# ScalarE's evacuation of every fourth tile, one Relu later in a conv stage

### Which function is being tuned?

```python
h = _act_quant(_bn(x, gamma1, beta1))          # clip to 0..1, 15 levels
wq1 = _weight_quant(w1) * pat1[None, None, :, :]   # pat1: centre and four edges
out = _conv3x3(h, wq1)
out = _act_quant(_bn(out, gamma2, beta2))      # needs mean and variance of all of out
wq2 = _weight_quant(w2) * pat2[None, None, :, :]
out = _conv3x3(out, wq2)
return out + x
```

### What does the change do?

In ScalarE's loop of the first conv's stage, the copy of bank 0's tile q back to X stands behind the Relus of tile q + 3, not of tile q + 2; the tail has one more step for it. The other engines' code is the same.

```diff
                         nc.scalar.activation(hu8[:, j % 4, b, :], X[:, bass.ds(t * TS_ + b, 1), :].rearrange("p a b -> p (a b)"),
                                              ACT.Relu, bias=b1[:, bass.ds(t * TS_ + b, 1)],
                                              scale=a1[:, bass.ds(t * TS_ + b, 1)]).then_inc(s["s_u1"], 1)
-                q = t - 2
-                if live(q, NT) and j == 2:
+                q = t - 3
+                if live(q, NT) and j == 3:
                     act.wait_ge(s["s_conv1"], q + 1)
                     settled(act)
                     nc.scalar.activation(X[:, bass.ds(q * TS_, TS_), :], bank[:, 0, :].rearrange("p (b q) -> p b q", b=TS_),
                                          ACT.Copy).then_inc(s["s_keep"][0], 1)
 
-            pipeline(act, NT, 4, 8, 2, step)
+            pipeline(act, NT, 4, 8, 3, step)
```

### What does the profiler show before the change?

The page is one execution under the profiler, slowest core; times in us unless marked ns, Lnnn a source line. Parts: engine busy times, 40 slices in busy tenths (PEclk is TensorE's granted clock), DMA queues, the critical chain, the costliest instruction groups (busy, mean ns, idle before and its releaser), DMA issues.

```text
span 1718.4 us, 33982 instructions
## 1 busy us (share of the span) xinstructions
PE 1511.8 (88%) x9294; PEld 1105.9 (64%) x9294; DVE 1416.5 (82%) x3542; ACT 1153.3 (67%) x2426; POOL 597.2 (35%) x693
## 2 busy tenths in 40 slices
PE   0068789999799947999999999999999999999994
PEld 0023222222398835888888888888888888888883
DVE  7978787787399945789889889989989989989985
ACT  1068576676576627677777776776776777777763
POOL 3134365675323101233333333333333333333321
PEclk9999675685799978999999999999999999999997
DMA  7900155565747740111221221221121121121122
GB/s 272 302 2 0 56 170 148 169 186 146 243 122 210 183 73 26 39 49 38 49 61 37 47 63 37 45 65 37 40 70 37 40 70 37 38 71 37 38 48 38
DMA packets 112513, 147.60 MB, mean 86 GB/s; under 512 B 7745, under 2 KB 98369, under 8 KB 110930
## 3 DMA queue, kind: packets, MB, share of 16 engines
q1 hardware_dynamic: 87250, 121.86, 21.7%
q0 software_dynamic: 25216, 25.17, 10.6%
HBM read 78.13 MB, written 68.88 MB: 86 GB/s over the span
## 4 chain that ended last, share of the span: by engine, by line
PE 30%; DVE 24%; issue 14%; POOL 10%; ACT 5%; DMA 2%; POOLq 1%; DVEq 1%; ACTq 0%; SPq 0%
PE bank L1153 10%; PE bank L1219 4%; PE bank L1199 4%; POOL x L407 3%; DVE X L917 3%; POOL whi L985 3%; ACT X L1026 3%; POOL ra L397 2%; PE bank L805 2%; DVE X L1366 2%; PE bank L1168 2%; DVE X L1338 2%; DVE X L1350 2%; PE bank L1178 2%; PE bank L1182 2%
## 5 line engine op out<-in xcount | busy, mean ns | idle before, releaser
L1153 PE MATMUL bank<-X 128*128 128x240 f16 (+1 forms) x5184 | 619.0, 273 | 4.2 <-ACT X L1016 3.5
L1153 PEld LDWEIGHTS bank<-X 128*128 128x128 f16 x5184 | 508.7, 99 | 77.3 <-issue 3.7
L991 POOL TENSOR_TENSOR X<-X 128x512 f16<-128x512 f32 x96 | 139.7, 1469 | 305.1 <-ACT X L1016 305.1
L494 PE MATMUL bank<-hbf,whi 128*128 128x480 bf16 (+2 forms) x640 | 195.8, 447 | 36.1 <-POOL hbf L377 18.8
L1026 ACT ACTIVATE X<-bank,X 128x256 f32<-128x256 f32 x256 | 118.0, 472 | 93.0 <-DVE X L1278 92.9
L494 PEld LDWEIGHTS bank<-hbf,whi 128*128 128x128 bf16 x640 | 68.3, 118 | 128.7 <-issue 69.2
L1278 DVE TENSOR_REDUCE X<-bank 128x2 f32<-128x512 f32 x128 | 85.5, 684 | 60.8 <-PE bank L1199 60.8
L1219 PE MATMUL bank<-X 128*128 128x256 f32 x512 | 124.3, 387 | 1.0 <-ACT X L1042 1.0
L1034 ACT ACTIVATE X<-X 128x256 f32<-128x256 f32 x256 | 109.1, 505 | 19.5 <-DVE X L1285 19.5
L1199 PE MATMUL bank<-X 128*128 128x256 f32 x512 | 121.4, 380 | 0.3 <-DVE X L1241 0.3
L970 POOL TENSOR_TENSOR X<-X,neghalf 128x4 f32<-128x4 f32 x32 | 48.7, 1522 | 186.2 <-DVE X L1246 186.2
(11 more groups left out here) (217 smaller groups left out, 3155.7 us busy)
## 6 DMA issues: line engine op xcount, KB each, us to landing
X<-in_x SPq DMA_DIRECT2D x32, 512.0 KB, 6.3
xin<-in_x SPq DMA_DIRECT2D x64, 256.0 KB, 2.8
x_scratch<-x SPq DMA_DIRECT2D x64, 256.0 KB, 2.0
xin<-x_scratch SPq DMA_DIRECT2D x32, 512.0 KB, 5.0
out<-x SPq DMA_DIRECT2D x32, 512.0 KB, 4.2
out<-wbuf POOLq DMA_DIRECT2D x32, 512.0 KB, 6.1
X<-in_band SPq DMA_DIRECT2D x8, 1536.0 KB, 9.6
xm_scratch<-xms SPq DMA_DIRECT2D x64, 128.0 KB, 2.4
```

The source lines that it names most:

```text
L494: ins = nc.tensor.matmul(o[:, :, yo, xo], w[:, n, tap, :], r[:, :, yi, xi], start=opens, stop=closes and tap == which[-1], skip_group_chec ...
L991: pool.tensor_tensor(vlo[:, r, n].rearrange("p k e x -> p (k e x)"), vf[:, n].rearrange("p k e x -> p (k e x)"), vhi[:, r, n].rearrange("p ...
L1153: ins = nc.tensor.matmul(o[:, :, xo], w[:, 3 * g + tap, m, :], v[:, r, pair, :, e, xi], start=(part == 0 and tap == 1 and e == 0), stop=(p ...
```

### What were the times without the change?

| | us |
|---|---|
| median of 3 runs | 1717.01 (1707.89 to 1718.81) |
| profiled execution, its own time | 1720.07 |
| its span in the trace | 1718.4 |
| PE busy | 1511.8 (88%) |
| DVE busy | 1416.5 (82%) |
| ACT busy | 1153.3 (67%) |
| POOL busy | 597.2 (35%) |
| first conv's stage: first Relu to last statistics | 93.7 to 185.2 |

### Did it help?

The edit saved 1.2% of the run time.

| | before | after |
|---|---|---|
| median (6 runs each) | 1713.34 us (1705.82 to 1718.81) | 1695.64 us (1684.06 to 1717.36) |
| ratio | | 0.988, 95% interval 0.983 to 0.993 |

The kernel became faster, by 17.7 us between the medians; 1705 us was forecast.

A forecast was written before the change was run, and what follows sets the result against it. ScalarE's idle time in the first conv's stage sets the pace. Four tiles go from 5.39 to 4.6 us, 0.79 us less, fifteen times, 11.8 us: 1717 - 12 = 1705 us, range 1697 to 1714 us.

The forecast's parts named there:

- the place, the mechanism and the sign: First conv's stage: ScalarE idles 0.87 us before each evacuation, awaiting that tile's matmuls; one more tile of Relu ahead makes it faster.
- the wait would close: At the first conv's evacuations, matmuls end about 0.14 us before ScalarE gets there, after 1.01 us more of Relu.
- nothing would be added: In the first conv's stage the change moves the evacuation behind one more tile of Relu and adds no work.
- the stage hands its gain on to the end: Only a short chain leads from the first conv's stage to the second conv, so the 11.8 us should reach the end.
- a lost clock or a VectorE that is late: First conv's stage: denser matmuls lose the clock, or VectorE's statistics delay its copy and TensorE; about 1724 us, slower 0.05.
- the size of the gain per group: Per four tiles of the first conv: 4.6 us instead of 5.39, 0.79 us less, fifteen times, 11.8 us.
- ScalarE's share: ScalarE's work per four tiles of the first conv, eight Relus plus evacuation: 4.03 + 0.50 = 4.53 us.
- three engines that are nearly equally loaded: Per four tiles ScalarE needs 4.53 us, TensorE 4.4 and VectorE 4.37, so 4.6 us was taken, not 4.53.
- the bound: The sixteen evacuation waits total 14.3 us, under 1%; more needs measurement luck or a better later clock; over 1% faster: 0.18.
- luck in the measurement: Named, beside a better clock later, as what a gain of more than the 14.3 us wait would need.
- its range: Whole kernel predicted at 1705 us, 1697 to 1714 us.

### Why the time fell, and by more than was forecast

**The main cause.** In the kernel before, ScalarE stood idle once in four tiles (1.43 and 0.76 us at first, then 0.84 to 0.89 us each time), at the evacuation of bank 0: it had come there before TensorE had ended that tile's matmuls. The Relus behind the evacuation needed nothing of it, but they are in the same instruction stream. With the evacuation one tile of two Relus later the wait is gone once the pipeline is full, four tiles take 4.41 us instead of 5.39, and the stage 81.4 and 80.0 us in two profiles instead of 95.1. Compared at equal TensorE clock (by a straight line of time over each run's mean granted clock, through 25 runs before and 14 after), the whole kernel is 14.4 us shorter. The Trainium skill's page "TensorE: Matmul & The Clock Gate" (Architectural detail: the array is 16× 32×32, not 1× 128×128) calls ScalarE's queue a strict FIFO; the trace agrees: no Relu ran ahead of a waiting evacuation in any of sixteen waits.

**It was a loop, which is why the whole wait came out.** The matmuls of tile q released the evacuation; behind it came the Relus of tile q + 3, then their cast, and only then the matmuls of tile q + 3; so TensorE ran dry, and its next tiles, with the next evacuation's among them, came late by as much. In the kernel before, this row of GpSimd follows on the evacuation at 136.00 us:

```profile
137.79 0.61 POOL L377 TENSOR_SCALAR hbf<-hu 128x512 bf16<-128x512 uint8 x1 [1.77 <-ACT hu L430]
```

The cast waited 1.77 us for the Relus, and TensorE's next matmuls, at 138.53 us, 0.56 us for the cast. With the evacuation moved back by only one of the two Relus the wait was 0.35 to 0.40 us, four tiles took 4.90 us, and the whole kernel was 6.7 us shorter at equal clock: each 0.49 us of Relu put ahead of the evacuation comes out of the loop, until ScalarE and TensorE have no gap left. After the change TensorE did 70 matmuls in 15.50 us without a pause.

**The prediction had the place, the mechanism and the sign right.** It said that the wait would close, that nothing would be added, that the stage hands its gain on to the end, and that neither the clock in the stage nor VectorE's statistics would take it back. All of this held: from 106 to 150 us the granted clock stayed at 1.00, and TensorE was busy for 43.82 of the 44 us, so that nothing held it back. The outcome that it set against this, a lost clock or a VectorE that is late, at about 1724 us, did not come; that time was given without a sum.

**The step that failed is the size of the gain per group**, forecast as 5.39 - 4.6 = 0.79 us, fifteen times 11.8. It was 5.39 - 4.41 = 0.98 us, or 14.7 (14.4 for the whole kernel at equal clock). Two parts of it were wrong.
- ScalarE's share was summed as 4.03 + 0.50 = 4.53 us. But the 4.03 us of eight Relus run to the end of the last one, and the next instruction starts some 0.1 us before that end when it hasn't to wait. Counted from start to start, nine instructions of 0.49 us are 4.41. An idle time of 0.87 us thus cost 0.98 us, as it also broke the overlap; and the second of the two Relus, which took away the last 0.38 us of idle time, brought 0.49 us (4.90 to 4.41). The Trainium skill's page "ScalarE: Activation LUTs" (What ACT_TABLE_LOAD costs) gives an overlap of about 93 ns for ACTIVATEs that follow each other; the trace agrees, with an evacuation that starts 0.10 us before the end of the Relus.
- 0.07 us more were put on for three engines that are nearly equally loaded. Nothing of this was seen: ScalarE and TensorE both ran without gaps, with the rings of four tiles as they were.

The same step fixed the bound: "the whole wait is 14.3 us, under 1%" took the profile's idle time for the most that could come out. That bound was short by only 0.4 us; 14.7 us are still under 1%, so a median lower by more than 1% is not the change alone.

**The rest of the miss is the reference and chance.** The forecast was counted from 1717 us, the median of three runs; 25 more runs of the same kernel had a median of 1714.6. And the median of the first six runs after the change was 17.7 us below that of the six before, of which 14.4 are the change; the means of the same runs are only 12.7 us apart. By the medians, the forecast of 1705.2 us was too high by 9.6 us: 2.6 are the mis-sized gain, 3.7 the reference (1717.0 for 1713.3), and the other 3.3 are chance in the two medians, the "luck in the measurement" that the prediction had named; that the median came out below its range is luck to that extent. The time of either kernel goes with the mean granted clock of its run, 10.1 us for each 0.01, and single runs of the changed kernel lay between 0.916 and 0.95. That the denser stage earns the later stages a better clock, which would make those extra microseconds part of the change, isn't borne out: over 14 runs the changed kernel's clock was higher by only 0.001, with a standard error of 0.003, and with 13.5 us put back as a pause at the stage's end the kernel took 1713.3 us against 1713.1 before (ratio 1.002, interval 0.999 to 1.005). By the slope, that standard error is 2.7 us: an effect of the clock of two or three microseconds stays open, which the runs can't tell from chance.

### What carries over to other kernels?

Where an engine shares one instruction stream between feeding a pipeline and emptying it, look whether an idle time in front of the emptying closes a loop through the whole pipeline, as it did here; if so, move the emptying behind as much of the feeding as the rings allow, and expect the whole wait back if no other engine is nearer to its limit. Count an engine's work per period from start to start in a stretch without waits: a group's row runs to the end of its last instruction, and a wait costs its length plus the overlap that it breaks. Read a gain of under 1% in the stage, or at equal clock, since the spread of single runs can be larger than it.

### What did the runs show of the hardware?

On one core the mean granted TensorE clock differed from run to run of one and the same program, from 0.916 to 0.95 for the changed kernel (a mean between the two levels, 0.5 and 1.00, that is 1.2 and 2.4 GHz). The difference lay behind the first conv: with the same work, what follows it took 1527.2 us in a run at 0.928 and 1538.9 us in one at 0.916. Most of it, 9.3 of 11.7 us, is in the first 280 us or so behind the stage (the run at 0.928, then the one at 0.916; stretch, its us, busy us and instructions of PE, PE's weight loads, DVE, ACT and POOL, granted clock, DMA share, GB/s):

```profile
176.12:450.00 273.88, 246.28 (x598) 77.19 (x599) 198.75 (x1026) 183.56 (x334) 161.93 (x257) 0.66 0.57 170
176.78:460.00 283.22, 262.62 (x593) 79.17 (x594) 199.01 (x1026) 183.40 (x334) 162.49 (x257) 0.60 0.55 161
```

VectorE and ScalarE did the same number of instructions in both (1026 and 334), in 273.88 us at a granted clock of 0.66 and in 283.22 us at 0.60. Behind these stretches the clock was 0.93 and then 0.99 in both runs. Correcting by the clock brought the scatter of 39 runs down to 1.5 us, which made a difference of 14.4 us readable to half a microsecond.
